# A graph kernel whose last three layers sum their messages in source order

## The chip, the cores and the metric

The program runs on one core of a Trainium2 chip, in one launch. The metric is the device time in microseconds; before the change it is 11,012.54 (the median of three runs, 11,009.74 to 11,017.21). A core has five engines with a queue of instructions each: TensorE (PE, with PEld for its weight loads), VectorE (DVE), ScalarE (ACT), GpSimd (POOL) and SyncE (SP), which here only issues transfers. All of them wait for each other through semaphores that are written out by hand. SBUF and PSUM have 128 partitions; all big arrays lie in DRAM.

## The reference

There are N = 100,000 nodes with 128 channels in x, and E = 50,000 edges with a source, a destination and 16 attributes. The edges arrive sorted by destination; sources are random.

```python
h = jnp.maximum(_layernorm(x, axis=-1), 0.0)
x = x + _L0_gnn_ref(h, edge_index, ...)          # GAT, 3 layers
h = jnp.maximum(_layernorm(x, axis=-1), 0.0)
x = x + _L1_gnn_ref(h, edge_index, edge_attr_16, ...)   # GIN, 3 layers
```

The GAT is a softmax over the edges that enter a destination, and its sums go to the destination (sorted). A GIN layer goes the other way, from destination to source:

```python
ee = ea @ enc_w + enc_b
src = x[ei[1]]                                   # rows of the destinations
h = jnp.concatenate([src, ee], axis=1) if concat else src + ee
agg = jax.ops.segment_sum(h, ei[0], num_segments=x.shape[0])   # by source
h = agg @ w1 + b1
h = jax.nn.relu(_bn_eval(h, g, be, rm, rv))
return h @ w2 + b2
```

Every node has a loop edge besides. The sum of the attributes by source is the same in all three GIN layers.

## The kernel before

Nodes go in NT = 196 tiles of 512 rows (4 rows a partition), two tiles to a pair: NA = 98 pairs. Edges go in R = 49 rounds of 8 x 128. Buffers alternate between two halves (s), and each engine's program is a loop over rounds or pairs. The order of work is the order in which each engine's code is written; nothing is scheduled by a planner.

The stages, in order of time:

- **A** (lines 500 to 660): the whole-array part of the three GAT layers, pair by pair.
- For each GAT layer m = 0, 1, 2: short scans over the scores of all edges, for m > 0 preceded by **P1** (`p1_gather`, L872 to L882; `p1_round`, L1714 to L1725): GpSimd gathers 8 x 128 source rows a round from DRAM by an indirect DMA (L880), VectorE takes the product of each with a vector (L1719), SyncE stores the rows again. Then **P2** (`p2_round`): TensorE sums the edges of each destination, and GpSimd scatters the finished rows to the layer's output (L897), 8 indirect DMAs a round. In layer 2, P2 also normalises its rows: VectorE's statistics end at L1909, GpSimd takes a reciprocal root (L906 to L910) before it scatters, ScalarE uses it (L1101).
- **D0** (`d_round`): the messages of GIN layer 0. GpSimd gathers 8 x 128 message rows a round (L937), VectorE builds for each 128 edges a matrix that says which of them share a source (L1974), TensorE multiplies the rows with it (L1395), ScalarE copies the sums to `dO` (L1124), and GpSimd adds them into the sums of all nodes in DRAM by an indirect DMA that accumulates (L928). A source that occurs in several groups of 128 is thus added to several times. Beside that, the normalisation of all nodes for the GIN runs: VectorE's statistics (L1941), ScalarE (L1137), loads and stores of 1 MB each a round, and the clearing of the sums of layer 1 (`layer_zeros`).
- **E0, E1, E2** (`e_pair`, `add_up`, `finish`): the dense part of GIN layer m over the 98 pairs of tiles: load the rows and their sums, add (L2053), turn (L1428), two multiplications (L1438, L1439) with a rectifier between (L1164), two more (L1451), bias (L2061), store (L695).
- **F1, F2** (`f_round`, `messages_in`, `f_add`): the messages of GIN layers 1 and 2. As edges are sorted by destination, GpSimd gathers the rows of layer m already while E of layer m - 1 runs (L990), as far as E has come (`NEED`, L984), and stores them as messages (L976). After the end of E the messages are loaded (L725), multiplied (L1405), copied (L1124) and added in DRAM (L928), into two arrays in turn. Two additions to one array must not overlap, as they may meet the same node:

```python
if not isinstance(i, int) or added(m, i, u):
    pool.wait_ge(d_a[u % len(add_to[m])], added(m, i, u))   # the last add to this array has landed
pool.sem_inc(s_gate, 1)
add_rows(m, u, fOI[:, s, u:u + 1])
```

## Time and profile before

| | |
|---|---|
| time, median of three runs | 11,012.54 us |
| span of the profiled execution | 11,987.6 us |
| busy, PE / PEld | 6,893.4 (58%) / 5,074.7 (42%) |
| busy, DVE / ACT / POOL | 5,115.2 (43%) / 4,287.9 (36%) / 6,474.1 (54%) |
| TensorE clock granted, mean | 0.738 |
| moved by DMA | 1,993.51 MB, mean 166 GB/s |

The profiled execution has no time of its own beside its span; the span is 975 us (8.9%) longer than the median of the runs that were not profiled. Shares of the whole span say little here, as the program is a row of stages with different limits, so the stages are read one by one. A line like `L928 POOL DMA_INDIRECT agg_d<-dO,fOI` is line 928, on GpSimd, an indirect DMA from the buffer dO to agg_d by the indices fOI. For GpSimd the profile's time of an indirect DMA is that of issuing it, and the landing is seen only where another engine waits for it.

### The profile page before, as it was taken

The page shows a single profiled execution, that of the slowest core. Times are in us where ns is not written, and L with a number is a line of the kernel's source. Part 1 is how long each engine was busy: PE and PEld are TensorE (multiplying, and loading weights), DVE is VectorE, ACT ScalarE, POOL GpSimd, SP SyncE. Part 2 cuts the span into 40 slices and gives each one's busy share as a digit, 9 for nine tenths or more (in the row PEclk, how much of TensorE's full clock was granted, in tenths as well). Part 3 has the DMA queues.
Part 4 walks back from the last instruction along what each step waited for, and adds up shares of the span by engine and source line. Part 5 has one row for each costly group of instructions (what it writes and reads, how often), then busy time and mean ns, then how long its engine had stood idle before and what let it go on. Part 6 is the DMA issues. An engine that isn't in the chain of part 4 may idle for free.

```text
span 11987.6 us, 165128 instructions
## 1 busy us (share of the span) xinstructions
PE 6893.4 (58%) x35048; PEld 5074.7 (42%) x35048; DVE 5115.2 (43%) x22823; ACT 4287.9 (36%) x9423; POOL 6474.1 (54%) x5862
## 2 busy tenths in 40 slices
PE   5666666772057600774222278885335898443999
PEld 3333334661046500663111156663224666332677
DVE  5666666663156612665344354442111222111444
ACT  5666664330023200553333244542112444111444
POOL 5666664456645565667777733335664444667000
PEclk8777777885578755886555588986556999555999
...
GB/s 151 177 172 180 174 176 143 128 128 157 188 144 129 122 187 183 165 168 146 157 148 158 157 240 229 234 227 145 106 111 141 214 218 208 70 59 56 251 259 245
DMA packets 1752479, 1993.51 MB, mean 166 GB/s; under 512 B 223261, under 2 KB 1191609, under 8 KB 1746000
## 3 DMA queue, kind: packets, MB, share of 16 engines
...
q8 instruction: 31, 0.51, 0.0%
...
## 4 chain that ended last, share of the span: by engine, by line
PE 19%; DMA 14%; issue 11%; POOL 3%; another core or an unknown queue 3%; ACT 1%; DVE 1%; POOLq 1%; SPq 0%; ACTq 0%; DVEq 0%
DMA agg_d<-dO,fOI 11%; PE ps L1451 8%; PE ps L1438 6%; POOL bO L937 2%; PE ps L1439 2%; DMA agg_d<-dO,dOI 2%; PE ps L1428 1%; ACT aT L1164 1%; DMA eET<-eaT_d 1%; POOL x_d L928 1%; DMA x_d<-dO,fOI 1%; PE ps L1395 1%; POOL agg_d L928 0%; DVE aH L2061 0%
## 5 line engine op out<-in xcount | busy, mean ns | idle before, releaser
L990 POOL DMA_INDIRECT bXs<-x_d,fGI x784 | 815.3, 1040 | 1125.0 <-DMA x_d<-aH 904.1
L1451 PE MATMUL ps<-W,aT 128*128 128x128 f32 x9408 | 1221.4, 292 | 287.0 <-ACT aS L1158 144.2
L1451 PEld LDWEIGHTS ps<-W,aT 128*128 128x128 f32 x9408 | 1176.9, 207 | 324.2 <-ACT aS L1158 164.9
L1124 ACT COPY dO<-ps 128x128 f32<-128x128 f32 (+1 forms) x1176 | 319.2, 272 | 2569.5 <-DMA agg_d<-dO,dOI 912.1
L1438 PE MATMUL ps<-aS,W1X 128*128 128x512 f32 x2352 | 1215.9, 597 | 13.7 <-DMA eET<-eaT_d 7.9
L1405 PE MATMUL ps<-bO,bNE 128*128 128x128 f32 x1568 | 572.9, 472 | 1083.2 <-ACT dO L1124 1069.7
L1164 ACT ACTIVATE aT<-ps,BNT,BNS 128x512 f32<-128x512 f32 x1176 | 889.8, 775 | 640.0 <-PE ps L1439 565.9
L1223 PE MATMUL ps<-aT,W 128*128 128x512 f32 x1176 | 824.5, 807 | 401.4 <-DVE aT L1615 270.7
L880 POOL DMA_INDIRECT bXs<-x_d,bGI x784 | 786.7, 1004 | 367.4 <-issue 241.4
L1405 PEld LDWEIGHTS ps<-bO,bNE 128*128 128x128 f32 x1568 | 381.4, 304 | 1265.9 <-issue 853.4
L928 POOL DMA_INDIRECT agg_d<-dO,fOI x392 | 606.2, 1546 | 362.8 <-ACT dO L1124 210.8
L2061 DVE TENSOR_TENSOR aH<-ps,B 128x512 f32<-128x512 f32 x588 | 401.3, 690 | 902.9 <-PE ps L1451 555.2
L1974 DVE TENSOR_SCALAR bNE<-ps,dK 128x128 f32<-128x128 f32 x1176 | 317.6, 343 | 1044.3 <-PE ps L1383 1012.6
L928 POOL DMA_INDIRECT agg_d<-dO,dOI x392 | 616.3, 1572 | 238.1 <-ACT dO L1124 106.1
L928 POOL DMA_INDIRECT x_d<-dO,fOI x392 | 605.6, 1545 | 233.3 <-ACT dO L1124 95.6
L897 POOL DMA_INDIRECT x_d<-bO,bOI x400 | 392.1, 980 | 513.1 <-DVE bO L1892 392.8
L1254 PE MATMUL ps<-ident,SC 128*98 128x128 f32 x12 | 3.3, 429 | 1143.0 <-DVEq L1771 1143.0
L1383 PE MATMUL ps<-ident,dK 128*128 128x128 f32 x1176 | 281.6, 420 | 641.5 <-issue 477.5
L1615 DVE TENSOR_TENSOR aT<-aT,aS 128x512 f32<-128x512 f32 x588 | 394.6, 686 | 541.1 <-ACT aS L1055 414.4
L1354 PE MATMUL ps<-bSW,bXd 128*128 128x128 f32 x2352 | 582.4, 339 | 9.2 <-issue 9.1
L1171 ACT ACTIVATE aH<-aH 128x512 f32<-128x512 f32 x392 | 245.3, 630 | 949.9 <-DVE aH L2061 790.0
L1438 PEld LDWEIGHTS ps<-aS,W1X 128*128 128x128 f32 x2352 | 427.8, 192 | 345.5 <-issue 310.3
...
## 6 DMA issues: line engine op xcount, KB each, us to landing
...
x_d<-aO SPq DMA_DIRECT2D x392, 256.0 KB
x_d<-aH SPq DMA_DIRECT2D x392, 256.0 KB
msg_d<-bXs SPq DMA_DIRECT2D x147, 512.0 KB
bXs<-msg_d SPq DMA_DIRECT2D x147, 512.0 KB
...
bXd<-agg_d SPq DMA_DIRECT2D x196, 290.0 KB
```

Source lines behind the costliest of these rows:

```text
L880: pool.indirect_dma_start(bXs[:, s, u, :], None, gat_src[m], bass.IndirectOffsetOnAxis(ap=bGI[:, s, 0, u:u + 1], axis=0), bounds_check=n_l ...
L897: pool.indirect_dma_start(gat_out[m], bass.IndirectOffsetOnAxis(ap=bOI[:, s, u:u + 1], axis=0), bOs[s][:, u, 0:C], None, bounds_check=n_la ...
L928: pool.indirect_dma_start(add_to[m][c], bass.IndirectOffsetOnAxis(ap=index, axis=0), dO[:, u, 0:AW[m]], None, bounds_check=n_last if whole ...
L990: pool.indirect_dma_start(fX[:, s, u, 0:C], None, gin_in[m], bass.IndirectOffsetOnAxis(ap=fGI[:, s, u:u + 1], axis=0), bounds_check=n_last ...
L1164: act.activation(eZ[:, k, h, :], ps[2 + 2 * k + h][:, :], ACT.Relu, bias=BNT[:, m, h:h + 1], scale=BNS[:, m, h:h + 1]).then_inc(e_zr, 1)
L1223: pe.matmul(ps[2 + k][:, :], W[:, m, :], aT[:, k, m, :], start=True, stop=True).then_inc(a_mm, 1)
L1354: mm = pe.matmul(cols(2 + u // 4, u % 4), pXd[:, rr, u, :], bSW[:, u, :], start=False, stop=True)
L1405: pe.matmul(ps[2 + u % 4][:, 0:C], dS[:, u, :], message_slot(s)[:, u, :], start=True, stop=True).then_inc(d_acc, 1)
L1438: pe.matmul(z, W1X[:, m, h * P:(h + 1) * P], eHT[:, k, :], start=True, stop=False)
L1451: mm = pe.matmul(ps[6 + k][:, j * P:(j + 1) * P], eZ[:, k, h, j * P:(j + 1) * P], W2[:, m, h, :], start=(h == 0), stop=(h == 1))
L1615: v.tensor_tensor(aT[:, k, m + 1, :], aT[:, k, m, :], aS[:, k, :], ALU.add).then_inc(a_xT, 1)
L2061: v.tensor_tensor(eO[:, k, :, :], ps[6 + k][:, :].rearrange("p (j c) -> p j c", j=J), bias, ALU.add).then_inc(e_v, 1)
```

## The change

The three GIN layers sum their messages in another order and write them in another way.

- **Sorting.** During P1 of GAT layer 1, VectorE sorts the 50,000 source keys with their edge numbers: a sorting network on 2 x 32,768 keys in 120 steps of a minimum and a maximum (`packed_step`), then 16 merging steps of 7 operations (`merged_step`); 19 times TensorE transposes the keys between them (`turn`). P1 of that layer is written out round by round in VectorE's program, three packed or two merging steps behind each round (`sort_part`). Ahead of P1 of layer 2, SyncE writes the sorted keys to DRAM and reads them back shifted by one, and VectorE derives which edge is the last of its source, and how many rounds of totals each pair of node tiles needs (`derive`, a new `NEED`).
- **Records.** In P2 of layer 0 each edge's attributes, destination and message index are stored as a record of 80 bytes (`record_ends`). In P2 of layers 1 and 2 GpSimd gathers these records in source order, half of each round's 8 in each layer (`records`: a copy and 4 indirect DMAs a round, behind the round's scatters), and SyncE stores them.
- **H0, H1, H2** take the place of D0, F1 and F2. A round gathers 8 x 128 rows in source order (`h_gather`), reads the keys of its 1,024 edges on all partitions (`key_load`, 512 KB), VectorE compares keys (hA, hIN), TensorE sums: 8 small products and one more give the total that is carried into each group of 128, then 16 products give each edge the sum of its source so far. ScalarE copies them out, and SyncE stores them in order (`totals_out`).
- **Storing.** When a layer's rounds are done, GpSimd loads the totals back (`totals_in`) and stores the last row of each source by plain indirect DMAs (`put_rows`); other rows have an index beyond the bound and are dropped. E of the layer starts beside it: `permit` on VectorE lets a pair be loaded when the rounds of stores that it needs have landed.
- **Clearing.** Layer 0 has one array of sums in place of two, layers 1 and 2 share one; both are cleared in P1. Nothing is cleared in D0/H0 or F1/H1.
- The gathers of layers 1 and 2 no longer run beside E, as their destinations are in no order; they start when E has ended.

```diff
+    sum_d = [dram("agg0_d", (NR, C + EA)), dram("agg1_d", (NR, C))]
+    agg_d = [sum_d[0], sum_d[1], sum_d[1]]
+    own_d = [dram("tot0_d", (R * P, U * (C + EA))), dram("tot1_d", (R * P, U * C))]
+    tot_d = [own_d[0], own_d[1], own_d[1]]
...
+    rec_d = dram("rec_d", (R * P, U * RW))
+    rs_d = dram("rs_d", (R * P, U * RW))
+    skey_d = dram("skey_d", (SIDE * P + P,))
...
+                if m == 2:
+                    sp.wait_ge(s_pri, 1)
+                    sp.wait_ge(s_srt, SORTED)
+                    sp.dma_start(skey_d[0:SIDE * P].rearrange("(b q c) -> q b c", b=4, q=P),
+                                 sK[1].rearrange("p (b c) -> p b c", b=4)).then_inc(s_dld, 16)
...
+                        sp.wait_ge(r_g[1 - s], 64 * ((m - 1) * RS[1 - s] + h + (s - 1) // 2 + 1))
+                        sp.sem_inc(s_gate, 1)
+                        sp.dma_start(rs_d[bass.ds((i - 1) * P, P), 4 * (m - 1) * RW:4 * m * RW],
+                                     RG[:, 1 - s, :, :].rearrange("p u w -> p (u w)")).then_inc(r_st[1 - s], 16)
...
+            def key_load(m, i, s):
+                if m or not isinstance(i, int) or i > 1:
+                    sp.wait_ge(h_m, m * R + i - 1)
+                    sp.sem_inc(s_gate, 1)
+                sp.dma_start(hKB[:, s, :, :].rearrange("p u e -> p (u e)"),
+                             skey_d[bass.ds(i * (U * P), U * P)].rearrange("(o n) -> o n", o=1)
+                             .to_broadcast([P, U * P])).then_inc(h_kb[s], 16)
...
+            def totals_out(m, i, s):
+                sp.wait_ge(h_ev, m * R + i + 1)
+                sp.sem_inc(s_gate, 1)
+                sp.dma_start(tot_d[m][bass.ds(i * P, P), :], hO[s][:, 0:U * AW[m]]).then_inc(h_st[s], 16)
...
+                    sp.wait_ge(e_ok, m * NA + p + 3)
...
+                def records(i, s, h, m=m):
+                    pool.wait_ge(r_st[s], 16 * (m * RS[s] + h))
+                    pool.sem_inc(s_gate, 1)
+                    pool.tensor_copy(rGI[:, s, :], IDX[:, 2, bass.ds(i * U + 4 * (m - 1), 4)]).then_inc(r_c, 1)
+                    pool.wait_ge(r_c, (m + 1) * R + i + 1)
+                    pool.sem_inc(s_gate, 1)
+                    for k in range(4):
+                        pool.indirect_dma_start(RG[:, s, k, :], None, rec_rows,
+                                                bass.IndirectOffsetOnAxis(ap=rGI[:, s, k:k + 1], axis=0),
+                                                bounds_check=edge_last, oob_is_err=False).then_inc(r_g[s], 16)
...
+                    if inside(i) and m:
+                        records(i, s, h)
...
-            def add_rows(m, u, index):
-                c = u % len(add_to[m])
-                whole = m > 0 and c == 0
-                pool.indirect_dma_start(add_to[m][c], bass.IndirectOffsetOnAxis(ap=index, axis=0),
-                                        dO[:, u, 0:AW[m]], None, bounds_check=n_last if whole else agg_last,
-                                        oob_is_err=not whole, compute_op=ALU.add).then_inc(d_a[c], 16)
...
-                if not isinstance(r, int) or U * r + u >= 2:
-                    pool.wait_ge(d_a[u % 2], added(0, r, u))
-                pool.sem_inc(s_gate, 1)
-                add_rows(0, u, dOI[:, u:u + 1])
...
+                def h_gather(i, s, n, m=m):
+                    r = m * R + i
+                    pool.wait_ge(h_gi, r + 1)
+                    if m or not isinstance(i, int) or i > 1:
+                        pool.wait_ge(h_sb, summed(m, i - 1))
                     pool.sem_inc(s_gate, 1)
                     for u in range(U):
...
+                        pool.indirect_dma_start(hX[:, s, u, 0:C], None, gin_in[m],
+                                                bass.IndirectOffsetOnAxis(ap=hGI[:, s, u:u + 1], axis=0),
+                                                bounds_check=n_last if m else edge_last, oob_is_err=False
...
+                def totals_in(i, s, n, m=m):
+                    if m == 0:
+                        pool.wait_ge(h_st[s], 16 * (n + 1))
+                    pool.sem_inc(s_gate, 1)
+                    pool.dma_start(fS[:, s, 0:U * AW[m]], tot_d[m][bass.ds(i * P, P), :]).then_inc(f_ld[s], 16)
+                    pool.tensor_copy(fOI[:, s, :], IDX[:, 5, bass.ds(i * U, U)]).then_inc(f_oi, 1)
+                def put_rows(i, s, n, m=m, totals_in=totals_in):
                     r = m * R + i
...
+                    pool.wait_ge(f_ld[s], 16 * (m * RS[s] + n + 1))
+                    pool.wait_ge(f_oi, r + 1)
                     for u in range(U):
...
+                        if u == 4:
+                            if not isinstance(i, int) or i > 0:
+                                pool.wait_ge(f_sc[1 - s], 16 * U * (m * RS[1 - s] + n + s))
+                                pool.sem_inc(f_done, 1)
+                            if not isinstance(i, int) or i < R - 1:
+                                totals_in(i + 1, 1 - s, n + s)
                         pool.sem_inc(s_gate, 1)
...
+                        pool.indirect_dma_start(agg_d[m], bass.IndirectOffsetOnAxis(ap=fOI[:, s, u:u + 1], axis=0),
+                                                fS[:, s, u * AW[m]:(u + 1) * AW[m]], None, bounds_check=n_last,
+                                                oob_is_err=False).then_inc(f_sc[s], 16)
...
+                def h_round(i, s, n, m=m):
+                    r, groups = m * R + i, h_groups[m]
+                    act.wait_ge(h_lp, r + 1)
+                    act.copy(hLS[:, s, 0:AW[m]], ps[6 + s][0:U + 1, 0:AW[m]]).then_inc(h_ls, 1)
+                    if m == 0 and past(i - 1):
+                        g_rows(i - 1, 0, 1 - s)
+                    for b, group in enumerate(groups):
+                        act.wait_ge(h_sb, summed(m, i) + b + 1)
+                        if b == 0 and (m or past(i - 2)):
+                            act.wait_ge(h_st[s], 16 * (m * RS[s] + n))
+                        ins = act.copy(hO[s][:, group[0] * AW[m]:(group[-1] + 1) * AW[m]],
+                                       ps[3 * s + b][:, 0:len(group) * AW[m]])
+                        if m == 0 and past(i - 1) and b < 2:
...
+                def h_round(i, s, n, m=m):
+                    r, groups, w = m * R + i, h_groups[m], AW[m]
+                    pe.wait_ge(h_g[s], 16 * U * (m * RS[s] + n + 1))
+                    pe.wait_ge(h_m, r + 1)
+                    last = ps[6 + s][0:U + 1, 0:w]
+                    first_round = isinstance(i, int) and i == 0
                     for u in range(U):
...
+                        mm = pe.matmul(last, hLM[:, s, u, :], hX[:, s, u, 0:w], start=(u == 0),
+                                       stop=(u == U - 1 and first_round))
+                    if not first_round:
+                        pe.wait_ge(h_ls, r)
+                        pe.wait_ge(h_t, m * (R - 1) + i)
+                        pe.sem_inc(s_gate, 1)
+                        mm = pe.matmul(last, hT[:, :], hLS[:, 1 - s, 0:w], start=False, stop=True)
+                    mm.then_inc(h_lp, 1)
+                    if m or past(i - 2):
+                        pe.wait_ge(h_ev, r - 1)
+                    def total(u, j, bank):
+                        return ps[3 * s + bank][:, j * w:(j + 1) * w]
+                    for b, group in enumerate(groups):
+                        pe.matmul(total(group[0], 0, b), hA[:, s, group[0], :], hX[:, s, group[0], 0:w], start=True,
+                                  stop=False)
+                    pe.wait_ge(h_ls, r + 1)
...
+            def packed_step(n):
+                k, b = PACKED[n]
+                now, to = sides(n)
+                if k > 7 and (b == k - 1 or b == 6):
+                    turn()
+                    sorted_one(turned_side(now, 0))
+                a0, a1 = pairs_of(now, b if b < 7 else b - 7)
+                b0, b1 = pairs_of(to, b if b < 7 else b - 7)
+                v.tensor_tensor(b0, a0, a1, ALU.min)
+                sorted_one(v.tensor_tensor(b1, a0, a1, ALU.max))
...
+            def sort_part(i):
+                if i == 0:
+                    pack()
+                lo, hi = 3 * i, min(3 * i + 3, len(PACKED))
+                for n in range(lo, hi):
+                    packed_step(n)
+                if i == len(PACKED) // 3:
...
+                for lo in range(0, NT // 2, part):
+                    k = min(part, NT // 2 - lo)
+                    over = nC[:, 0:k * R].rearrange("o (p i) -> o p i", i=R)
+                    link(v.tensor_tensor(over, THR[:, lo:lo + k].unsqueeze(2).to_broadcast([1, k, R]),
+                                         FK[:, :].unsqueeze(1).to_broadcast([1, k, R]), ALU.is_gt))
+                    link(v.tensor_reduce(NCNT[:, lo:lo + k], over, axis=mybir.AxisListType.X, op=ALU.add))
+                link(v.tensor_scalar(NEED[:, :], NCNT[:, :], 1.0, None, ALU.max))
...
+                if m == 1:
+                    for i in range(R):
+                        p1_round(i, i % 2, i // 2)
+                        sort_part(i)
...
+                    v.tensor_tensor(hA[:, s, :, :], hKB[:, s, :, :], own.unsqueeze(2).to_broadcast([P, U, P]),
+                                    ALU.is_equal)
...
+                    v.scalar_tensor_tensor(out=hIN[s][0:U + 1, :, :], in0=hKB[0:U + 1, s, :, :],
+                                           scalar=hLK[:, s:s + 1], in1=STEP[0:U + 1, :, :], op0=ALU.is_equal,
+                                           op1=ALU.mult).then_inc(h_m, 1)
...
+                def permit(p, m=m):
+                    rounds = v.value_load(NEED[0:1, bass.ds(p, 1)], min_val=1, max_val=R)
+                    v.wait_ge(f_done, rounds + m * R)
+                    v.sem_inc(e_ok, 1)
```

In GpSimd's program, a round of P2 in layer 2 (bMV: statistics, y_d: output rows, rec_d: the records). Before:

```order
L906 TENSOR_SCALAR bRS<-bMV 128x8
L908 TENSOR_TENSOR bRS<-bRS,mhalf 128x8
L910 TENSOR_TENSOR bNR<-bRS,bNG 128x8
L890 REGISTER_ALU
L897 DMA y_d<-bO,bOI 100000x128 x8
```

The same round in the changed program:

```order
L998 TENSOR_SCALAR bRS<-bMV 128x8
L1000 TENSOR_TENSOR bRS<-bRS,mhalf 128x8
L1002 TENSOR_TENSOR bNR<-bRS,bNG 128x8
L960 REGISTER_ALU
L967 DMA y_d<-bO,bOI 100000x128 x8
L981 ISA
L983 ISA
L983 COPY rGI<-IDX 128x4
L984 REGISTER_ALU
L987 DMA RG<-rec_d,rGI 128x20 x4
```

Behind the 8 scatters a copy and 4 gathers have come in, ahead of the next round's reciprocal root.

In GpSimd's program at the passage from E of one GIN layer to the messages of the next (x_d: the layer's rows, NEED: how far E must have come, agg_d and x_d: what is added to). Before, two of the 49 rounds of gathers and the first additions:

```order
L984 TENSOR_LOAD NEED
L984 ISA x2
L986 REGISTER_ALU
L990 DMA bXs<-x_d,fGI 128x128 x8
L976 DMA msg_d<-bXs 128x1024 x2
L928 DMA x_d<-dO,fOI 100000x128
L928 DMA agg_d<-dO,fOI 100864x128
```

In the changed program, the last rounds of gathers and the first rounds of stores (aT: hX, the gathered rows; aYG: fS, the totals):

```order
L1029 DMA aT<-x_d,hGI 128x128 x16
L1044 DMA aYG<-tot_d 128x1024
L1045 COPY fOI<-IDX 128x8
L1059 DMA agg_d<-aYG,fOI 100864x128 x4
L1044 DMA aYG<-tot_d 128x1024
L1045 COPY fOI<-IDX 128x8
L1059 DMA agg_d<-aYG,fOI 100864x128 x8
```

The additions in two arrays by turns are gone; four of a round's stores stand ahead of the next round's load.

In VectorE's program in P1 of GAT layer 1 (bXs: gathered rows, bGI: the next indices, SC: scores, aX: here the keys that are sorted). Before, the end of a round and the start of the next:

```order
L1719 ISA bDT 128x1
L1712 COPY bGI<-IDX 128x16
L1725 COPY SC<-bDT 128x8
L1719 ISA bTL,bDT<-bXs,VR 128x128
L1719 ISA bDT 128x1
```

In the changed program, the same place between two of the early rounds:

```order
L1962 ISA bDT 128x1
L1955 COPY bGI<-IDX 128x16
L1968 COPY SC<-bDT 128x8
L1852 TENSOR_TENSOR aX<-aX 128x32x8
L1853 TENSOR_TENSOR aX<-aX 128x32x8
L1852 TENSOR_TENSOR aX<-aX 128x64x4
L1853 TENSOR_TENSOR aX<-aX 128x64x4
L1852 TENSOR_TENSOR aX<-aX 128x128x2
L1853 TENSOR_TENSOR aX<-aX 128x128x2
L1962 ISA bTL,bDT<-bXs,VR 128x128
```

Six operations of 256 elements a partition stand behind the copies that GpSimd's next gathers wait for.

## Rows read from the trace of the kernel before

**Rows 1.** Busy time by stage, P1 of layer 1 to E2; the first row names the columns.

```profile
core 0: us, PE busy (x) PEld busy (x) DVE busy (x) ACT busy (x) POOL busy (x), PEclk, DMA share, GB/s
2795.00:3376.00 581.00, 7.20 (x24) 4.38 (x24) 114.39 (x889) 0.00 (x0) 393.30 (x392) 0.50 0.57 186
3411.00:4178.00 767.00, 559.24 (x3628) 493.17 (x3626) 507.54 (x2742) 240.78 (x631) 384.98 (x392) 0.82 0.40 126
4795.00:5552.00 757.00, 529.41 (x3609) 489.07 (x3608) 507.33 (x1998) 374.98 (x1022) 496.63 (x539) 0.84 0.51 161
5553.00:6938.00 1385.00, 340.22 (x1174) 260.96 (x1172) 547.09 (x3380) 419.56 (x1226) 1022.54 (x785) 0.54 0.65 153
6950.00:8182.00 1232.00, 1041.71 (x5888) 770.10 (x5888) 596.78 (x1373) 603.07 (x980) 450.00 (x480) 0.92 0.71 233
8183.00:9137.00 954.00, 363.11 (x1168) 268.84 (x1168) 122.51 (x479) 104.59 (x392) 615.06 (x402) 0.52 0.53 109
9144.00:10215.00 1071.00, 929.54 (x5104) 666.43 (x5104) 261.32 (x403) 505.58 (x784) 428.55 (x479) 0.94 0.66 209
10217.00:11099.00 882.00, 353.98 (x1168) 265.00 (x1168) 119.26 (x479) 104.49 (x392) 612.69 (x401) 0.53 0.42 59
11106.00:11987.00 881.00, 869.26 (x5096) 622.13 (x5096) 379.75 (x588) 400.08 (x588) 0.00 (x0) 0.99 0.83 255
```

**Rows 2.** The chain of waits in F1, by line.

```profile
by line: DMA agg_d<-dO,fOI 67.8%; issue 19.2%; POOL x_d L928 6.4%; DMA x_d<-dO,fOI 3.8%; POOLq L1005 0.7%; DMA bXs<-x_d,fGI 0.6%; POOL bXs L990 0.6%; POOLq L1006 0.4%; POOLq L1003 0.4%; POOLq L400 0.2%; POOLq L1001 0.1%; POOL msg_d L976 0.0
```

**Rows 3.** Group of GpSimd's adding scatters: busy, mean ns | idle before, releasers.

```profile
L928 POOL DMA_INDIRECT agg_d<-dO,fOI x392 | 606.2, 1546 | 362.8 <-ACT dO L1124 210.8 <-issue 150.0 <-DMA x_d<-dO,fOI 2.1
```

**Rows 4.** Timeline, a gather round in P1: GpSimd's last gathers, VectorE's start.

```profile
3016.74 1.00 POOL L880 DMA_INDIRECT bXs<-x_d,bGI  x1 [0.31 <-issue]
3018.04 1.00 POOL L880 DMA_INDIRECT bXs<-x_d,bGI  x1 [0.30 <-issue]
3020.55 0.29 DVE L1719 CUSTOM_DVE_ANT_0 bTL<-bXs,VR 128x128 f32<-128x128 f32 x1 [10.12 <-DMA bXs<-x_d,bGI]
```

**Rows 5.** Timeline of GpSimd, a round of P2 in layer 2 of the GAT.

```profile
5218.94 0.97 POOL L897 DMA_INDIRECT y_d<-bO,bOI  x1 [0.30 <-issue]
5222.10 0.24 POOL L906 TENSOR_SCALAR bRS<-bMV 128x8 f32<-128x8 f32 x1 [2.19 <-DVE bNG L1909]
5225.03 1.08 POOL L897 DMA_INDIRECT y_d<-aT,bOI  x1 [0.65 <-issue]
5227.69 0.97 POOL L897 DMA_INDIRECT y_d<-aT,bOI  x1 [0.30 <-issue]
5228.97 0.98 POOL L897 DMA_INDIRECT y_d<-aT,bOI  x1 [0.31 <-issue]
```

**Rows 6.** Group of VectorE's row products in P1 of layer 1.

```profile
L1719 DVE CUSTOM_DVE_ANT_0 bTL<-bXs,VR 128x128 f32<-128x128 f32 x392 | 90.6, 288 | 344.1 <-DMA bXs<-x_d,bGI 300.5 <-issue 36.5 <-remote 5.0
```

**Rows 7.** VectorE operations of 136 and of 512 elements a partition.

```profile
L2044 DVE TENSOR_TENSOR eQ<-eQ,eB 128x136 f32<-128x136 f32 x98 | 29.6, 302 | 3.4
L2053 DVE TENSOR_TENSOR aO<-bXd,aX 128x512 f32<-128x512 f32 x294 | 190.9, 689 | 443.7 <-PE ps L1428 270.7 <-DMA bXd<-agg_d 76.5 <-remote 68.9
```

**Rows 8.** Timelines of TensorE in D0 and in E2.

```profile
6250.82 2.25 PE L1395 MATMUL ps<-bO,bNE 128*128 128x145 f32 x8
11500.68 3.74 PE L1451 MATMUL ps<-W,aT 128*128 128x128 f32 x32
```

**Rows 9.** ScalarE's normalisation in D0, one group of two.

```profile
L1137 ACT ACTIVATE aYG<-bXs,gNM,gRS 128x128 f32<-128x128 f32 x400 | 164.3, 485 | 1.3 <-DVE gNM L1960 1.3
```

**Rows 10.** DMA issues: KB each, median us to landing.

```profile
msg_d<-bXs POOLq DMA_DIRECT2D x98, 512.0 KB, 3.6
```

**Rows 11.** Busy time in two stretches, of E0 and of E2; columns as in rows 1.

```profile
7060.00:7160.00 100.00, 88.55 (x520) 64.05 (x520) 53.05 (x121) 54.01 (x89) 39.45 (x43) 0.98 0.82 266
11120.00:11220.00 100.00, 99.34 (x588) 71.31 (x587) 43.62 (x68) 44.88 (x66) 0.00 (x0) 1.00 0.84 260
```

**Rows 12.** VectorE's waits in E1: total, times, longest.

```profile
DVE aH L2061 <- remote: 177.9, 30, 8.1
```

715 lines of the change are left out of this document (415 added, 300 removed).

## The prediction

> **What bounds the kernel now.** I read busy time by stage first, because the program is a row of stages [rows 1]. After the GAT come D0 (1385 us), E0 (1232), F1 (954), E1 (1071), F2 (882) and E2 (881): 6405 of the 11,988 us of the profiled execution. In D0, F1 and F2 no compute engine is over 40% busy and the clock granted to TensorE averages 0.52 to 0.54, nearly all at the lower of its levels, 1.2 GHz; GpSimd is busy 65 to 74%. The chain of waits in F1 says why: 68% of it is the landing of `agg_d<-dO,fOI`, the adding scatter [rows 2]. Such a scatter is issued in 1.55 us [rows 3], but the next one to the same array has to wait for its landing: 392 pieces in 954 us are 2.43 us each. E2 is another world: TensorE 99% busy at a clock of 0.99 to 1.00, DMA at 255 to 260 GB/s [rows 1, 11]. P1 and P2 are in between. In P1 GpSimd issues a gather every 1.30 us [rows 4], 10.4 of a round of 581/49 = 11.9 us; in P2 a scatter every 1.28 us [rows 5], 10.2 of 767/49 = 15.7 us in layer 1.
>
> **The change part by part** (times of the profiled execution; its only time is the span of 11,987.6, 8.9% over the median of the runs).
>
> *The message stages.* D0, F1 and F2 lose every adding scatter. What is left for GpSimd in a round of H is 8 gathers x 1.30 = 10.4 us. TensorE has 25 products (8 + 1 + 16): four of 145 columns take 2.25 us at the lower clock in D0, 0.56 each, and 16 of 128 columns 3.74 us at full clock in E2, 0.23 each (a product of this kind shows as two rows) [rows 8], so a round takes some 5.8 us at full clock and 12.4 at the lower one (0.56 x 128/145 = 0.50 each). A buffer of gathered rows comes round every second round: gathers 10.4, landing 1.5 (from the end of the last issue, 3019.04, to VectorE's start at 3020.55 [rows 4]), 9 products, a copy of some 0.5, 15 products, at the lower clock 10.4 + 1.5 + 4.5 + 0.5 + 7.5 = 24.4 for two rounds, 12.2 each; at full clock GpSimd's 10.4. I take 11.8, between the two, as TensorE would be busy most of a round and the clock has risen in P2, at 73% busy, to 0.82 [rows 1]. With 22 us for filling and draining, H1 and H2 take 49 x 11.8 + 22 = 600 each: -354 and -282. Bounds 10.4 to 14.
>
> H0 has the normalisation of all nodes besides. It loads 1.05 MB, stores 1.05 MB, gathers 0.52, reads 0.52 of keys and 0.08 of records, and stores 0.59 MB of totals a round: 3.8 MB. The highest rate in any stretch that I asked for is 266 GB/s [rows 11]; at 255, E2's mean, 3.8 MB take 15.0 us. ScalarE needs 16 x 0.485 = 7.8 [rows 9] and some 2 for copies. So 49 x 15.0 + 20 = 755, -630. Bounds 11.5 (as H1 at its lower end, with ScalarE's waits) to 18.
>
> *Storing beside E.* 49 rounds of 8 stores x 1.28 and a load and a copy of some 0.9 give 11.2 us a round [rows 5], 549 us, beside E's first half. A pair of tiles covers half as many nodes as a round of stores covers sources on average, so E, at 9 to 12 us a pair, needs a round every 18 to 24 us: E is held up only at its start, until some three rounds have landed; I take 30 us for each layer. But the stores move 25 to 28 MB in and about 20 MB out (79% of the edges are the last of their source, as sources are random), some 84 GB/s on top of E. E2 alone moves 255. Held to 266, E2 keeps 182 of its 255 GB/s during 549 us and loses 157: 881 + 157 + about 10 for a longer store phase + 30 = 1080, +199. E1 already ran beside as many bytes of gathers and message stores; VectorE waited 178 us there for stores that had not landed [rows 12]. I keep 1030 of its 1071, and 30 for the start: -11. E0 loses one of two loads of sums and the addition of the two; at 98 pairs of about 11.7 us I take 1150 + 30: -52.
>
> The Trainium skill says otherwise of the limit: "DMA: Bandwidth & Descriptors" (Where 436 GB/s comes from) puts transfers between HBM and SBUF at about 358 GB/s for a core. By that figure E2's 255 + 84 would fit and the 157 us go; it is the first rival below. No row here shows more than 266.
>
> *The records.* In P2 of layers 1 and 2 GpSimd gets a copy (0.3) and four gathers x 1.30, with a wait on its own copy: 5.85 us a round behind the scatters. In layer 2 it has no room: from 5222.10, the root, to 5225.03, the first scatter, are 2.9 us, 8 scatters take 10.2, and it idles 2.2 [rows 5]. 2.9 + 10.2 + 5.85 = 18.95 against 757/49 = 15.45: +171. What queues behind the records is the next round's root, for which ScalarE and then the store wait. In layer 1, 10.2 + 5.85 = 16.05 against 15.65, and SyncE now waits for the records before it loads the rows of the round after next; I take 16.7: +50. Bounds for both +100 to +350. Layer 0 gets two copies a round, within 5 us of idle time: 0.
>
> *The sort.* 256 elements take 0.42 us, between 0.30 for 136 and 0.69 for 512 [rows 7]. (2 x 120 + 7 x 16) x 0.42 = 148 us, 19 transpositions of some 2.7 = 51, sign changes, packing and unpacking about 25, waits between steps about 26: 250 us, or 5.1 a round. VectorE is busy 114 of 581 us in P1 and waits 300 us of it for the gathers [rows 1, 6]. The work fits, and GpSimd loses only where a round holds two transpositions or the merging: +25. If the cover is gone: +250. At the start of P1 of layer 2 the derivation (8 operations on one partition, about 1.4 each) and the trip through DRAM come in: +20. Start-up: +3.
>
> Sum: -354 - 282 - 630 + 199 - 11 - 52 + 171 + 50 + 25 + 20 + 3 = -861, so 11,127 in the profiled execution. I scale by 11,012.5/11,987.6 = 0.9187: 10,220. Subtracting 861 from the median would give 10,150; and if the 975 us by which the profile is longer lie in the stages that lose most, the gain is smaller, some 10,400.
>
> **The rivals.**
>
> *The stores cost E almost nothing.* For it: the DMA engines are 84% busy at 260 GB/s [rows 11], which would allow 309 at full. Against it: no stretch reaches it. E2 would be 881 + 30, E1 960, E0 1100: 308 less, 10,819, scaled 9,940.
>
> *The sort does not hide.* The Trainium skill, "SBUF — State Buffer" (SBUF: two separate sides), says that VectorE's two-port operations lock GpSimd out, so that it writes no descriptors. As a mechanism here: every operation of the sort delays the gathers by its length, P1 takes up to 250 more; 11,352, scaled 10,430. Against it: in P2 VectorE is busy two thirds of the time with operations on two inputs, and GpSimd's scatters still take 0.97 to 1.08 us [rows 5].
>
> *The keys arrive late; slower than before.* SyncE issues the load of round i + 1's keys only after round i - 1 is copied out, and all 128 partitions read the same 4 KB, which no row shows. A 512 KB transfer lands in 3.6 us [rows 10]. The loop over two rounds is the load L, 3.5 for the masks, 4.5 + 0.5 + 7.5 on TensorE and ScalarE, 1.3 for the copies: 17.3 + L. Below L = 6 it hides. It eats the gain of 861 when 49 x ((T - 15.0) + 2 x (T - 11.8)) reaches it, at rounds of T = 18.7, so from L = 20 on; at L = 24 the three H stages grow by 147 x (20.7 - 12.9) = 1150 and the time is 12,277, scaled 11,280.
>
> **How the numbers follow.** My forecast, 10,220, has 0.56 (own range 9,950 to 10,550); free stores 0.20; the sort in the way 0.13; late keys 0.07; stores that do not run beside E at all, +549 - 30 in each layer, 1557 more, 0.02; a mixture near no change 0.02. The range takes in the first three, H at 10.4 and at 14 us a round, and the two ways of scaling: 9,800 to 10,750. Faster by over 0.2% (about what a measurement of this kernel can tell from no change): 0.90; slower 0.08; same 0.02.
>
> **What would show it.** Right: no chain through landings in H; gathers 1.30 us apart there, rounds of 10.4 to 14 us; GpSimd without idle time in P2 of layer 2 at about 19 us a round; E2's first half at 250 to 270 GB/s with a clock below 1 and its second half as before; P1 of layer 1 within 30 us. Wrong: TensorE or VectorE in H waiting long for `hKB`, P1 of layer 1 growing with the sort, E2 as short as now, or pairs of E waiting for permits beyond the first.

## The result and the profile after

The changed kernel takes 11,474 us (median of four runs, 11,465 to 11,486), the kernel before 11,015 (11,010 to 11,019): a ratio of 1.0419, 95% interval 1.0404 to 1.0434. The forecast was 10,220. It missed the sign, not only the size.

The profiled execution of the changed kernel spans 11,465.2 us, as long as its runs. That of the kernel before, on which the forecast rests, spans 11,987.6, 8.9% over its runs. So before the two traces may be compared, the kernel before was profiled once more (experiment 1). Its second execution spans 11,015.0 us, like its runs. Busy time by stage in that second execution of the kernel before; the first row names the columns, the stages are P2 of layers 0, 1 and 2, D0, E0, F1 and E2:

```profile
core 0: us, PE busy (x) PEld busy (x) DVE busy (x) ACT busy (x) POOL busy (x), PEclk, DMA share, GB/s
2024.00:2568.00 544.00, 449.92 (x3632) 424.76 (x3632) 501.59 (x2744) 241.10 (x631) 393.58 (x392) 0.93 0.60 178
...
3128.00:3670.00 542.00, 451.12 (x3634) 424.75 (x3632) 501.58 (x2745) 240.82 (x631) 396.32 (x392) 0.93 0.56 179
...
4228.00:4978.00 750.00, 525.66 (x3609) 488.70 (x3608) 506.85 (x1996) 374.93 (x1022) 495.86 (x539) 0.83 0.51 163
4980.00:6378.00 1398.00, 342.01 (x1176) 262.74 (x1174) 549.36 (x3380) 419.18 (x1226) 1021.05 (x785) 0.53 0.64 152
6392.00:7425.00 1033.00, 979.64 (x5919) 713.76 (x5917) 592.76 (x1381) 606.79 (x988) 472.63 (x487) 0.99 0.86 282
7429.00:8361.00 932.00, 357.77 (x1136) 263.82 (x1136) 121.23 (x469) 102.11 (x384) 606.88 (x394) 0.52 0.52 106
...
10128.00:11010.00 882.00, 870.40 (x5096) 622.45 (x5096) 378.75 (x587) 399.40 (x588) 0.00 (x0) 0.99 0.83 255
```

The same view of the changed kernel: P2 of layer 0, P1 and P2 of layer 1, P2 of layer 2, H0, E0, H1, E1, H2, E2:

```profile
2035.00:2587.00 552.00, 454.04 (x3632) 430.25 (x3630) 505.42 (x2743) 241.17 (x631) 412.66 (x486) 0.93 0.68 188
2589.00:3115.00 526.00, 21.78 (x80) 14.58 (x80) 260.38 (x1293) 0.00 (x0) 397.00 (x392) 0.50 0.61 206
3158.00:4070.00 912.00, 524.43 (x3630) 501.91 (x3630) 510.48 (x2742) 241.14 (x631) 595.91 (x632) 0.77 0.37 112
...
4632.00:5727.00 1095.00, 523.08 (x3611) 501.39 (x3610) 510.29 (x1997) 395.44 (x1022) 719.04 (x779) 0.73 0.38 115
5731.00:7199.00 1468.00, 584.28 (x2448) 366.41 (x2448) 421.38 (x2278) 373.96 (x994) 423.23 (x392) 0.58 0.40 126
7220.00:8261.00 1041.00, 972.71 (x5876) 707.12 (x5877) 462.21 (x1175) 609.35 (x979) 440.86 (x490) 0.98 0.70 224
8266.00:8938.00 672.00, 618.90 (x2448) 409.35 (x2448) 142.97 (x340) 69.39 (x146) 409.60 (x392) 0.62 0.36 114
8942.00:9851.00 909.00, 865.14 (x5090) 620.57 (x5091) 261.65 (x391) 512.10 (x783) 438.67 (x490) 0.98 0.76 242
9856.00:10513.00 657.00, 618.63 (x2448) 409.74 (x2448) 142.89 (x340) 69.40 (x146) 408.69 (x392) 0.62 0.37 117
10517.00:11459.00 942.00, 881.25 (x5095) 625.52 (x5096) 378.46 (x585) 399.29 (x588) 447.68 (x490) 0.97 0.88 288
```

Put beside each other, with what the forecast took for each stage (all in us):

| stage | before, first profile [rows 1] | before, second | forecast of after | after |
|---|---|---|---|---|
| P1 of layer 1 | 581 | 523 | 606 | 526 |
| P2 of layer 1 | 767 | 542 | 817 | 912 |
| P2 of layer 2 | 757 | 750 | 928 | 1095 |
| D0 / H0 | 1385 | 1398 | 755 | 1468 |
| F1 / H1 | 954 | 932 | 600 | 672 |
| F2 / H2 | 882 | 860 | 600 | 657 |
| E0, E1, E2 | 1232, 1071, 881 | 1033, 896, 882 | 1180, 1060, 1080 | 1041, 909, 942 |

Against the second profile H1 and H2 gain 463 us, and that is all the gain there is. P2 of layers 1 and 2 lose 715 (370 and 345), H0 loses 70 where 643 were to be gained, the E stages lose 81. The rest of the 450 us between the two spans, 47, lies in P2 of layer 0, P1, the scans, the derivation and the gaps between stages.

### The profile page after: what moved, and what is told of

The parts are those of the page before. It is cut to its first block, busy times and chain, and to the rows that moved or that the text cites. A ratio compares the mean times of both kernels' runs of the same rounds, so it can differ in the third digit from the quotient of the medians.

```text
span 11465.2 us, 167530 instructions
## 1 busy us (share of the span) xinstructions
PE 7428.5 (65%) x38956; PEld 5343.6 (47%) x38956; DVE 5067.7 (44%) x21687; ACT 4222.4 (37%) x8737; POOL 6391.0 (56%) x6557
## 4 chain that ended last, share of the span: by engine, by line
PE 37%; issue 9%; DMA 9%; POOL 9%; DVE 3%; SPq 3%; ACT 3%; DVEq 0%; POOLq 0%; ACTq 0%
PE ps L1541 8%; PE ps L1528 8%; PE ps L1480 4%; PE ps L1500 3%; POOL bXs L942 3%; PE ps L1499 3%; POOL aT L1029 2%; DMA hRB<-rs_d 2%; PE ps L1529 2%; DMA eET<-eaT_d 2%; ACT aYG L1205 2%; PE ps L1446 2%; PE ps L1518 2%; PE ps L1447 1%; POOL y_d L967 1%
## 5 line engine op out<-in xcount | busy, mean ns | idle before, releaser
L1029 POOL DMA_INDIRECT aT<-x_d,hGI x784 | 818.3, 1044 | 1243.3 <-DMA x_d<-aH 766.7
L1059 POOL DMA_INDIRECT agg_d<-aYG,fOI x1176 | 1204.0, 1024 | 461.1 <-issue 321.3
L1480 PE MATMUL ps<-aT,hLM 128*9 128x128 f32 (+1 forms) x2352 | 536.5, 419 | 1011.1 <-DVE aH L2242 442.4
L1029 POOL DMA_INDIRECT aT<-gc_d,hGI x392 | 423.2, 1080 | 1033.6 <-DVE hGI L2217 924.8
L1480 PEld LDWEIGHTS ps<-aT,hLM 128*9 128x9 f32 x2352 | 298.7, 132 | 1222.2 <-DVE aH L2242 422.6
L1446 PE MATMUL ps<-aH,bXs 128*128 128x128 f32 x1152 | 303.0, 356 | 621.8 <-DMA bXd<-x2c_d 342.6
L1296 PEld LDWEIGHTS ps<-ident,aT 128*128 128x128 f32 x2352 | 364.8, 176 | 448.7 <-issue 242.3
L903 POOL DMA_INDIRECT bXd<-in_x_dram,bGI x392 | 425.8, 1086 | 220.5 <-issue 152.9
L1446 PE MATMUL ps<-bNE,bXs 128*128 128x128 f32 x1200 | 309.8, 350 | 362.0 <-DVE aH L2088 164.1
L1446 PEld LDWEIGHTS ps<-aH,bXs 128*128 128x128 f32 x1152 | 245.6, 264 | 640.4 <-issue 612.9
```

Of the source, the lines that this page charges most:

```text
L903: pool.indirect_dma_start(to, None, x, bass.IndirectOffsetOnAxis(ap=bGI[:, s, t, u:u + 1], axis=0), bounds_check=n_last, oob_is_err=False) ...
L1029: pool.indirect_dma_start(hX[:, s, u, 0:C], None, gin_in[m], bass.IndirectOffsetOnAxis(ap=hGI[:, s, u:u + 1], axis=0), bounds_check=n_last ...
L1059: pool.indirect_dma_start(agg_d[m], bass.IndirectOffsetOnAxis(ap=fOI[:, s, u:u + 1], axis=0), fS[:, s, u * AW[m]:(u + 1) * AW[m]], None, b ...
L1446: pe.matmul(cols(2 + u // 4, u % 4), bXs[:, s, u, :], pA[s][:, u, :], start=True, stop=False)
L1480: mm = pe.matmul(last, hLM[:, s, u, :], hX[:, s, u, 0:w], start=(u == 0), stop=(u == U - 1 and first_round))
```

## The experiments

The stage times below are read as above: P2 from TensorE's first product to GpSimd's last scatter, H from the first gather to the last product. In the changed kernel P2 of layers 1 and 2 take 912 and 1095, H0 to H2 1468, 672 and 657. Experiments 1 and 3 to 8 are one execution each, the profiled one. Over all executions whose edit leaves a stage alone, P2 and H0 repeat within 5 us, H1 and H2 within 15.

### 1. The kernel before, profiled again

No edit.

> The kernel before, unchanged, profiled once more. The profiled execution on which the forecast rests took 11,988 us, the runs 11,013, while the profiled execution of the changed kernel took 11,465, as long as its runs. P2 of layer 0, in which the change adds only two small copies a round, takes 766 us in the one profile and 551 in the other. Theory A (the 975 us belong to that one execution and not to the kernel): the span is about 11,010 here, P2 of layer 0 takes about 550 us and P2 of layer 1 about as much, so that the forecast's stage times were wrong to begin with. Theory B (a profile always lengthens this kernel, or P2 of before is really that slow and other stages make up for it): span about 11,990 with P2 of layer 0 at 766, or span 11,010 with P2 still near 766.

Measured: a span of 11,015.0, P2 of layer 0 at 544, of layer 1 at 542. Theory A holds: the 975 us were that one execution's. They lay in P2 of layers 0 and 1 (222 and 225), in the three E stages (199, 175, 0) and in P1 (58 and 56), hardly in the stages that the change replaces (D0 -13, F1 and F2 22 each). One trace of them could be seen in the first execution. TensorE's eight transpositions a round in P2 have no wait between them. These rows give their count and, under "issue", the pauses ahead of them in us and their number; first in the first execution, then in the second:

```profile
L1339 PE MATMUL ps<-ident,pFE x1176: 269/273/477, 2021.3 to 5483.9; 128*128 128x128 f32 x196
...
  issue: 579.4, 692
```

```profile
L1339 PE MATMUL ps<-ident,pFE x1176: 272/273/477, 2017.8 to 4911.4; 128*128 128x128 f32 x196
...
  issue: 66.3, 44
```

579 us of pauses in which the engine waited for nothing that the profile shows, against 66. What caused them stays open. With the forecast's own time for each stage that it priced (for P1, the sort, the derivation and the start-up its +25, +20 and +3) and the second profile for the rest, the sum is 10,790 and not 10,220: by this count 570 us of the miss came from reading one execution that did not agree with the runs, and from spreading its excess over all stages by one factor. Counted by gains, the forecast's 861 off 11,015.0 would be 10,154, so the share of the trace depends on the count; what it did to single terms is said below.

### 2. H0: the next round's records loaded one round earlier

```diff
-    if not isinstance(i, int) or i < R - 1:
-        key_load(m, i + 1, 1 - s)
-        if m == 0:
-            record_load(i + 1, 1 - s)
+    if not isinstance(i, int) or i < R - 2:
+        key_load(m, i + 2, s)
+        if m == 0:
+            record_load(i + 2, s)
```

> SyncE issues the loads of a round's keys and records one round earlier, ahead of the normalisation's loads and stores. In the changed kernel H0 takes 1468 us, 30 us a round. Theory Q (one round's loop through the in-order queues: SyncE's stores of normalised rows, which wait for ScalarE, stand before the load of the next records; VectorE waits for these records before it builds the masks of the round at hand; TensorE waits for the masks and ScalarE's normalisation for TensorE): the loop then spans two rounds, H0 takes 15 to 17.5 us a round, 735 to 860 in all, and the time falls by 600 to 730, to 10,740 to 10,870. Rival W (H0 is bound by the work itself: bytes, or ScalarE's 9 us between TensorE's products): H0 stays above 1350 and the time above 11,350. H1 and H2 are expected to stay at 672 and 657, as TensorE is busy 92% of them.

Where the theory came from: one round of H0 in the timeline of the changed kernel, from one load of records to the next (start, length, engine; in brackets the idle time before and what ended it):

```profile
6310.08 1.05 SPq L689 DMA_DIRECT2D hRB<-rs_d  x1
6315.26 0.17 DVE L2216 CAST IDX<-hRB 128x8 f32 x1 [22.12 <-DMA hRB<-rs_d]
...
6317.27 1.26 DVE L2242 SCALAR_TENSOR_TENSOR aH<-bXd,hLK,STEP 9x1024 f32<-9x1024 f32 x1
...
6318.59 3.94 PE L1480 MATMUL ps<-aT,hLM 128*9 128x145 f32 x16 [18.32 <-DVE aH L2242]
...
6322.91 0.27 ACT L1181 COPY hLS<-ps 9x145 f32<-9x145 f32 x1 [20.55 <-PE ps L1486]
...
6330.33 1.65 ACT L1205 ACTIVATE aYG<-bXs,gNM,gRS 128x128 f32<-128x128 f32 x4
...
6334.54 3.42 SPq L702 DMA_DIRECT2D gd_d<-aYG  x4
6338.23 0.73 SPq L707 DMA_DIRECT2D tot_d<-aO  x1
...
6340.04 1.04 SPq L689 DMA_DIRECT2D hRB<-rs_d  x1
```

VectorE, TensorE and ScalarE are idle for 18 to 22 of these 30 us, each waiting for the one before it. It is so over the whole stage; VectorE's waits there (total, times, longest):

```profile
DVE IDX L2216 <- DMA hRB<-rs_d: 1006.6, 48, 22.8
```

The load of records takes 5.2 us. VectorE takes the indices of the next round's gathers out of them first, in program order, and only then builds the masks of the round at hand (3.3). TensorE waits for the masks, ScalarE for TensorE (4.3) before it goes on with the normalisation (9.1). SyncE stores the normalised rows and only then loads the next records (8.0). 30.0 together, one round's loop.

Measured: 10,889 us, 0.9889 of the kernel before (0.9873 to 0.9906), and H0 falls from 1468 to 861, 17.6 us a round. So the loop was the price of H0, and the rival (bytes, or ScalarE's work) falls: the same work is done in 59% of the time. H0 is at the upper end of what was expected and the time 19 us above it; H1 and H2 took 676 and 686.

### 3. The same loop cut at VectorE

The copy of the gather indices goes behind the masks, SyncE's order stays:

```diff
-    if not isinstance(i, int) or i < R - 1:
-        gather_index(i + 1, 1 - s, n + s)
     v.wait_ge(h_kb[s], 16 * (m * RS[s] + n + 1))
     ...
                            op1=ALU.mult).then_inc(h_m, 1)
+    if not isinstance(i, int) or i < R - 1:
+        gather_index(i + 1, 1 - s, n + s)
     if past(i - 1):
```

> VectorE takes the indices of the next round's gathers out of the records behind the masks of the round at hand, not ahead of them; SyncE's order is as in the changed kernel. Theory Q: the masks of a round no longer wait for the next round's records; the loop then goes over two rounds: SyncE 8, landing 5.2, eight gathers 10.4, their landing 1.5, products 4.4, ScalarE 9.1, together 39 us or 19.5 a round: H0 about 955 us, and the time about 10,960. Rival W (the work itself): H0 stays above 1350. Rival S (SyncE's wait alone, VectorE's order plays no part): H0 stays at 1468.

Measured: 11,333 us, H0 at 1325, 27 us a round. The number expected, 955, was wrong, and the timeline of this kernel says why:

```profile
6341.51 0.17 DVE L2216 CAST IDX<-hRB 128x8 f32 x1 [18.38 <-issue]
6341.59 0.17 DVE L2217 CAST hGI<-hRB 128x8 int32<-128x8 f32 x1
6341.71 0.14 DVE L2249 COPY hT<-hTV 9x1 f32<-9x1 f32 x1
6341.95 0.25 DVE L2200 RECIPROCAL gRS<-gSQ 128x16 f32<-128x16 f32 x1
...
6342.63 0.27 ACT L1181 COPY hLS<-ps 9x145 f32<-9x145 f32 x1 [14.37 <-PE ps L1486]
...
6343.18 1.65 ACT L1205 ACTIVATE aYG<-aX,gNM,gRS 128x128 f32<-128x128 f32 x4 [0.27 <-DVE gNM L2206]
```

Two more things of the round at hand stood behind the moved wait: the carried column (`hT`, which TensorE's last product of the group needs) and the scales of the normalisation (`gNM`, which ScalarE needs). The masks and TensorE's first eight products had left the loop: ScalarE's copy (`hLS`) now starts 1.1 us after the records are there, against 7.7 before (6315.26 to 6322.91). Of these some 6.5 us a round only 2.9 are kept, because the next part of the loop grew. Between its pieces of the normalisation ScalarE copies TensorE's sums, and TensorE is slower in this H0:

```profile
5733.00:7058.00 1325.00, 767.39 (x2448) 488.63 (x2448) 423.85 (x2295) 386.96 (x1005) 417.25 (x392) 0.55 0.45 139
```

It is busy 767 us with as many records of products as took 584 in the changed kernel, at a granted clock of 0.55 instead of 0.58, and ScalarE's copies wait 240 us for it in the stage instead of 104, 2.8 us more a round. Why TensorE was slower here stays open.

### 4. The copy of the indices at the very end of VectorE's round

The edit of experiment 3, with the two lines behind `g_stats` at the end of `h_round`.

> VectorE takes the next round's gather indices out of the records at the very end of its round, behind the masks, the carried column and the normalisation's scales and statistics. In the experiment that moved it behind the masks alone, the carried column and the scales still stood behind it and H0 took 27 us a round. Theory Q: nothing of the round at hand waits for the next round's records any more; the loop goes over two rounds, 39 us together: 19.5 to 21 a round, H0 955 to 1030, the time about 10,960 to 11,040. Rival S (SyncE's order alone sets the loop): H0 at 1300 or more.

Measured: 11,089 us, H0 at 1082, 22 us a round. The loop does open when nothing of the round at hand stands behind the wait, and SyncE's order alone (1300 or more) is ruled out. The size was off: two rounds take 44 us, not the 39 that were added up.

### 5. The nine-row products widened to 128 rows

```diff
-    mm = pe.matmul(total(u, j, b), hIN[s][0:U + 1, u, :], hLS[:, s, 0:w], ...)
+    mm = pe.matmul(total(u, j, b), hIN[s][:, u, :], hLS[:, s, 0:w], ...)
```

with `hLS` on 128 partitions, and its other rows and those of `hIN` set to zero once for each stage.

> The products with the sums carried over from earlier tiles take 128 rows in place of 9, the further rows zero; everything else as in the changed kernel. In H1 TensorE is busy 92% at a granted clock of 0.62, in P2 82% at 0.93. Theory K (the few rows of these products go with the low clock): the granted clock in H1 and H2 rises to 0.9 or more, a round falls from 13.6 to 10.8 to 11.5 us, H1 and H2 from 672 and 657 to 530 to 570 each, the time by about 220. Rival N (the rows make no difference, the gaps while TensorE waits do): clock 0.62, H1 and H2 within 15 us of 672 and 657.

H1 and H2 of this kernel, in the columns of the stage rows above:

```profile
8191.00:8758.00 567.00, 363.03 (x2448) 284.39 (x2448) 146.67 (x342) 69.47 (x147) 410.58 (x392) 0.80 0.43 135
9670.00:10245.00 575.00, 359.31 (x2448) 281.92 (x2448) 146.60 (x342) 69.99 (x147) 411.85 (x392) 0.79 0.43 133
```

Measured: 11,196 us. The records of products are as many (2448), but TensorE spends 363 us on them instead of 619, and the granted clock is 0.80 instead of 0.62. H1 and H2 fall by 105 and 82, H0 by 74 (1394). Theory K holds in kind; the clock rose to 0.80, not to 0.9, and H2 is 5 us above the range. So in the changed kernel H1 and H2 were bound in the main by TensorE at a low clock (92% busy; in the chain of waits of H1 its products have 62%, GpSimd's gathers and their landing 27%), and with the clock they come near GpSimd's pace, 8 x 1.30 = 10.4 us of a round of 11.6.

### 6. P2 without the reordering of the records

```diff
-    for k in range(4):
-        pool.indirect_dma_start(RG[:, s, k, :], None, rec_rows, ...).then_inc(r_g[s], 16)
+    pool.dma_start(RG[:, s, :, :]..., rec_d[bass.ds(i * P, P), ...]).then_inc(r_g[s], 16)
```

> Leaves the reordering of the records out: in P2 of layers 1 and 2 GpSimd issues one plain load of as many records a round in place of four gathers; all waits and the store stay. In the changed kernel these stages take 911 and 1094 us. Theory G (GpSimd's own instructions): a round loses four gathers of 1.38 and gains a load of about 0.9, 4.6 us: layer 1 about 685, layer 2 about 870, the time about 11,020. Rival L (the wait of SyncE for the records to land before it loads the rows of a later round sets the pace): layers at 850 and 1030 or more, time above 11,350.

Measured: 11,241 us, P2 of layers 1 and 2 at 797 and 977. That lies between the two theories: four gathers fewer give 115 and 118 us back of 370 and 345.

### 7. The record store at the end of SyncE's round

The timeline of P2 in the changed kernel, layer 1, shows what the rest could be; SyncE, then GpSimd and TensorE:

```profile
3503.62 0.36 SPq L633 DMA_DIRECT2D rs_d<-RG  x1
...
3524.50 0.38 SPq L633 DMA_DIRECT2D rs_d<-RG  x1
...
3525.67 0.39 SPq L608 DMA_DIRECT2D bXd<-x1c_d  x1
...
3540.83 0.36 SPq L633 DMA_DIRECT2D rs_d<-RG  x1
```

```profile
3521.88 1.00 POOL L987 DMA_INDIRECT RG<-rec_d,rGI  x1 [0.30 <-issue]
```

```profile
3531.08 0.77 PE L1446 MATMUL ps<-aH,bXs 128*128 128x128 f32 x2 [11.02 <-DMA bXd<-x1c_d]
```

GpSimd's last gather of records ends at 3522.88; they land, SyncE stores them at 3524.50, and only then loads the rows of a later round, for which TensorE has waited 11.02 us when it starts at 3531.08. From these rows to the scatters that stand ahead of the next records on GpSimd goes a second round: 37.2 us from the first store shown to the third, 18.6 a round.

```diff
-    record_parts(i, s, h)
+    if m == 0:
+        record_parts(i, s, h)
     ...
+    if m:
+        record_parts(i, s, h)
```

> In P2 of layers 1 and 2 SyncE waits for a round's gathered records and stores them at the end of its round, not ahead of the loads of the next round's rows. GpSimd's order is unchanged. Theory L (a loop over two rounds: scatters 10.2, records 5.9, their landing 2, then the held-up rows 5.5, TensorE, ScalarE and VectorE about 13, 37 us or 18.6 a round): without the wait GpSimd is the bound, 16.1 us a round in layer 1 and 19.0 in layer 2, P2 takes 790 to 820 instead of 911 and 930 to 970 instead of 1094, the time 11,200 to 11,260. Rival G (GpSimd's records cost more than their instructions and are the bound already): 911 and 1094 stay, 11,474.

Measured: 11,305 us, P2 at 825 and 1004. Theory L holds (the rival expected no change), though the stages are 5 and 34 us above the range: the wait was worth 87 and 91 us. In the chain of waits of both layers GpSimd's instructions and issue now have 96%, so GpSimd is the bound, as the theory had it.

### 8. Both edits of P2

> Leaves the reordering of the records out (one plain load a round on GpSimd in place of four gathers) and has SyncE store them at the end of its round; H is as in the changed kernel. With only the gathers left out P2 of layers 1 and 2 took 784 and 953 us, with only the store moved 816 and 988. Theory (what is left of the lengthening is GpSimd's own instructions, 4 x 1.38 a round): without both, P2 comes back to the kernel before but for the plain load and its copy, some 0.9 to 1.2 us a round: 580 to 610 in layer 1 (540 before) and 780 to 820 in layer 2 (748 before), the time 10,880 to 10,960. Rival (the loads of records share a resource with the loads of rows, or the wait stays): 700 or more in layer 1.

The times that this text names for the two earlier experiments are 9 to 24 us less than those above, which begin at TensorE's first product. P2 of layers 1 and 2 of this kernel:

```profile
3167.00:3780.00 613.00, 474.35 (x3639) 449.42 (x3637) 507.55 (x2748) 241.18 (x631) 435.18 (x488) 0.89 0.53 166
4340.00:5117.00 777.00, 524.40 (x3612) 487.26 (x3610) 510.51 (x1997) 374.98 (x1022) 566.50 (x635) 0.82 0.51 162
```

Measured: 10,871 us. P2 comes back to within 71 and 27 us of the kernel before. Each edit alone gives 87 to 118 us a stage, both together 299 and 318: each is hidden in part by the other. The records' price is two things, GpSimd's four gathers and the wait that they put in front of SyncE's loads. Beside the gathers the wait is worth 87 and 91 us, without them 184 and 200.

### 9 and 10. The repairs together

Experiment 9 joins experiments 2 and 7 and has SyncE store the normalised rows of H0 before it loads the next ones:

```diff
-    if not isinstance(i, int) or i < R - 1:
-        sp.wait_ge(g_n, 4 * J * i)
-        g_load(i + 1, 1 - s)
     g_store(i - 1)
+    if not isinstance(i, int) or i < R - 1:
+        g_load(i + 1, 1 - s)
```

> Three moves on SyncE together: keys and records of H loaded one round earlier; in H0 the stores of normalised rows before the loads of the next ones; in P2 the store of gathered records at the end of the round. With the first alone the time was 10,889 and H0 took 17.1 us a round in a loop of ScalarE's normalisation 7.3, SyncE's loads 2.3 and stores 3.4 and their landing 4. Theory Q and L: the stores of three tiles now go out during the normalisation, a round of H0 falls to 13 to 14.5 us (-130 to -200), P2 of layers 1 and 2 loses 110 and 145; the time is 10,430 to 10,520. Rival (another bound stands just behind): above 10,700.

Measured: 10,613 us, 0.9633 of the kernel before (0.9617 to 0.9649). H0 fell from 861 to 768, less than expected (15.7 us a round, not 13 to 14.5), and P2 to 825 and 1004; the time is 93 us above the range.

Experiment 10 adds the products of 128 rows.

> The three moves on SyncE together with the products of 128 rows. The three moves gave 10,613 us, with H0 at 753, H1 and H2 at 658 (clock 0.63 to 0.64); the wider products alone took 100 us off H1 and 80 to 90 off H0 and H2. Theory (the gains add, as the one shortens waits between rounds and the other TensorE's own time): H1 and H2 550 to 580 each at a clock above 0.8, H0 650 to 740 and the time 10,340 to 10,430. Rival (in H0 the loop through the queues no longer runs over TensorE, so only H1 and H2 gain): H0 at 740 to 760, time 10,420 to 10,460.

P2 of layers 1 and 2, H0, H1 and E2 of this kernel:

```profile
3161.00:3985.00 824.00, 523.62 (x3637) 499.43 (x3636) 510.51 (x2746) 241.09 (x631) 603.20 (x632) 0.80 0.41 124
4544.00:5550.00 1006.00, 535.62 (x3613) 494.41 (x3611) 510.25 (x1998) 374.83 (x1022) 748.81 (x779) 0.75 0.41 125
5554.00:6277.00 723.00, 394.17 (x2448) 296.73 (x2448) 417.39 (x2266) 374.47 (x1004) 415.69 (x392) 0.77 0.80 255
7339.00:7918.00 579.00, 356.08 (x2448) 280.08 (x2448) 147.68 (x342) 69.74 (x147) 416.43 (x392) 0.79 0.42 132
...
9409.00:10353.00 944.00, 877.54 (x5096) 624.72 (x5096) 380.42 (x588) 399.07 (x588) 449.84 (x490) 0.97 0.89 288
```

Measured: 10,362 us, 0.9410 of the kernel before (0.9395 to 0.9426) and 1113 us below the changed kernel. H0 takes 723 us at 255 GB/s. H1 and H2, 674 and 678 in experiment 9, take 579 and 578, so the effect of experiment 5 repeats. The stages and the time lie in the expected ranges; the clock, 0.79, is just under the 0.8 expected. This version beats both: the change pays 3.7% once the waits that came with it are out of the way (experiment 9), and 5.9% with the wider products.

## Why the prediction was wrong

The miss is 1254 us: by the count of experiment 1, 570 from the trace that it was read from, 675 from the stages (11,465 of the profiled execution less 10,790), and 9 between that execution and the median. By its own steps, first what came out dearer, then what came out cheaper:

- **H0, 755 forecast, 1468 measured: +713.** The step that failed is the loop. The forecast priced a round of H0 by its bytes (15.0 us) and let everything else lie beside them. It priced a loop only in the rival of the late keys, over two rounds, and asked there how long the load takes. The load was not long: the records took 5.2 us from issue to use, the keys, by the page's list of transfers, 5.3. What counted was what stood in front of it in SyncE's queue (the stores of normalised rows, and so ScalarE) and what stood behind it in VectorE's (the masks, the carried column, the scales). Each of these orders was in the code; the forecast followed none of them all the way round. That rival came out on the right side of zero, with a chance of 0.07, but by another mechanism than its own. With the loop opened (experiment 10) H0 takes 723 us at 255 GB/s, against 755 by the forecast at the same rate. So the work itself fits into the time that was forecast, but that the two agree so well is in part luck: the forecast took its rate from E2, where TensorE is 99% busy, and in this H0 the DMA engines are 80% busy and TensorE waits 254 us for VectorE's masks, so the bytes alone do not set its time.
- **P2 of layers 1 and 2, 817 and 928 forecast, 912 and 1095 measured: +262.** GpSimd's share was counted nearly rightly (16.05 and 18.95 us a round; with SyncE's wait moved, 16.8 and 20.5 were measured). The forecast named SyncE's wait for the records and gave it 0.65 us a round in layer 1 and nothing in layer 2. It costs 87 and 91 us (experiment 7), as it holds back rows that TensorE needs a round later; the other 8 and 76 us over the forecast are GpSimd's rounds, longer than counted.
- **The base of P2 of layer 1.** The forecast found 15.65 us a round there [rows 1], so 5.4 us of idle time on GpSimd beside its scatters. In the execution that agrees with the runs a round takes 11.1, of which scatters are 10.2: nearly no idle time was left for the records to lie in. The lengthening was to be 50 us and was 370.
- **H1 and H2, 600 each forecast, 672 and 657 measured: +129.** The mechanism was right: no chain through landings of adding scatters [rows 2] is left, GpSimd's gathers are 1.30 us apart and 10.4 to 14 us a round was the bound (13.7 and 13.4 measured). The term that was mis-sized is TensorE's clock: a rise was expected as TensorE is busy most of a round; it was 92% busy at a granted clock of 0.62. The clock is not all of it: by the forecast's own price at the lower clock, 12.4 us of TensorE a round, H1 would be 630. TensorE took 12.6 and idled 53 us in H1, where 22 were allowed for filling and draining.
- **Stores beside E, 3320 forecast for the three stages, 2892 measured: -428.** Of this, 290 are E0 and E1, and there the trace was at fault: its E0 and E1 were 199 and 175 us too long, and the forecast kept most of that. Against the second profile they are 8 and 13 us longer, where 52 and 11 were to be gained. The other 138 are E2, and there the ceiling of 266 GB/s [rows 11] was wrong: the second profile of the kernel before already shows 287 to 289 in stretches of E0. With the stores beside it E2 reaches this rate; the second row is a stretch that holds only the last two stores:

```profile
10860.00:10960.00 100.00, 97.68 (x570) 69.39 (x569) 42.78 (x66) 44.79 (x66) 76.56 (x82) 1.00 0.99 329
...
11120.00:11220.00 100.00, 100.00 (x606) 73.00 (x605) 44.52 (x69) 46.54 (x69) 1.87 (x2) 1.00 0.84 259
```

  That stretch is the fastest; over the 560 us from 10560 to 11120 the rate is 304 to 329 GB/s and TensorE is idle 27 us. About half of E2's 60 us over the kernel before is the wait at its start: TensorE is busy 9.8 of the first 43 us, before 37.8. In this the first rival was right: its condition that the extra bytes fit holds. (Its sum is off: its three times are 349 us below the forecast's, not 308.) The figure that the Trainium skill gives in "DMA: Bandwidth & Descriptors" (Where 436 GB/s comes from), about 358 GB/s, is not reached in any stretch read here; the DMA engines' share is 0.99 at 329.
- **The sort, +25 forecast.** It hides: P1 of layer 1 takes 526 us against 523, with VectorE busy 260 instead of 104. VectorE's work is 156 us; the forecast's 250 held 148 for its steps and about 25 for signs and packing, the rest for TensorE's transpositions and waits. The lock of GpSimd by VectorE that the Trainium skill describes in "SBUF — State Buffer" (SBUF: two separate sides) leaves no mark here: with 156 us more of VectorE's work beside the gathers the stage is 3 us longer.
